# A scan pipeline on one core: the output y is closed in SBUF instead of PSUM, dt is kept doubled, two buffers and two PSUM banks change owner, and the slot table is new

## The chip, the core and the metric

The kernel runs on one core of a Trainium2 chip. The metric is the device time of one execution in microseconds (us), as the median of several runs. The engines are TensorE (PE), VectorE (DVE), ScalarE (ACT), GpSimd (POOL) and SyncE (SP), which here only issues DMAs.

## The reference, cut to what matters

The program is a chain of four residual blocks over 8 sequences of 512 tokens with 256 features: linear attention, a mixture of 8 experts, a selective state-space block, and the same mixture of experts again. The change lies in the state-space block alone:

```python
xz = x @ in_proj_w.T
xc, z = jnp.split(xz, 2, axis=-1)
u = conv1d_causal(xc, conv_w) + conv_b          # 4 taps, 512 channels
dt = jnp.clip(jax.nn.sigmoid(u @ dt_w.T + dt_b), 0.0001, 1.0)
A = -jnp.exp(A_log)                             # (512 channels, 16 states)
Bm, Cm = u @ B_w.T, u @ C_w.T
# over the 512 tokens:
dA = jnp.exp(jnp.clip(dt[:, :, None] * A, -5.0, 5.0))
state = dA * state + dt * B * u + 1e-06
y = jnp.sum(state * C, axis=-1) + D * u
out = (y * jax.nn.silu(z)) @ out_w.T
```

## The kernel before, in words

The state-space block takes each sequence (a **batch**, b = 0 to 7) by channels on the partitions and tokens along the row. The 512 channels are 4 blocks (k) of 128; there are 16 states (n). One **slot** is one pair (n, k): a scan over 512 tokens. So a batch has 64 slots, q = 4n + k, and the recurrence has 512. In each slot

- ACT makes the decay exp(dt * A) into a ring of 5 buffers (`m_decay`, L706) and one of the four chunks of the next state's input dt * B * u, token-major (`m_input`, L716);
- PE turns that input to channel-major by four 128x128 transposes into one of three PSUM banks (`m_spread`; the helper `turned`, L1263);
- DVE scans (`m_scan`, L1161): data0 is the decay in SBUF, data1 is PSUM, the result goes to a state buffer in SBUF (`m_h`, 7 of them of 4x512);
- every four slots POOL multiplies the finished state by C, broadcast over the partitions (`c_product`, L469, one instruction over 4x512 elements with both inputs in SBUF), and from the third state on issues a DMA that adds the product onto the buffer of the batch's first even or odd state (`add_on`, L478). So y arrives as two partial sums, the even and the odd chain.

Around this **main loop** each engine's instructions are placed by tables of slot numbers, written out by hand at the top of the file. PE prepares the next batch (convolution `m_conv` L1518, dt `m_dtmm` L1549, B and C, transposes of u and dt) and its gate z (`m_zmm` L1583), and projects the last batch's output (`m_out` L1593). ACT evacuates these. DVE closes the last batch: `m_skip` puts D * u into PSUM bank 4 or 5 (L1107), `m_add` adds the even and the odd chain onto it there (L1117), `m_final` multiplies by the gate into `m_sz` (L1123). It also does `m_gate` (L1098), `m_clip` and `m_weigh` (L1080, L1092), and the residual and its statistics (L1132, L1137).

Every engine runs its queue in order. PE may be three slots ahead of DVE at most:

```python
if g >= 3:
    t.wait_ge(S("m_scan"), g - 2)
```

ACT may make at most five decays ahead of the scans. A wait of one placed instruction therefore holds up all that is queued behind it, the slot's transposes or decays among it.

The parts that the change touches are `m_norm`, `m_xtcopy`, `m_uevac`, `m_thevac` on ACT; `m_clip`, `m_weigh`, `m_skip`, `m_add`, `m_final`, `m_close` on DVE; `m_turn`, `m_bcmm`, `m_zmm`, `m_out` on PE; and the store of C on SP (L375, before the loop of loads L381). At the end of a batch PE turns the normalised rows of the batch after the next (`m_turn`), into banks that z also uses, so it waits for `m_gate`.

Of the kernel before, what the change touches and what calls it, by code (L numbers as in the profile page):

```python
# [58 lines left out]
XT_AT = (60, 62)


UC_AT = (7, 15, 22, 32)
UTC_AT = (10, 18, 25, 35)
BCC_AT = 37
TH_AT = (37, 41, 47, 52)
ZTH_AT = (54, 56, 58, 60)
NORM_AT = (52, 53, 55, 57)
# [3 lines left out]
ADD_AT = ((8, 9, 16, 17), (11, 12, 18, 19))  # L71
FINAL_AT = (13, 14, 20, 21)
UPDATE_AT = (33, 49)
STAT_AT = (34, 35, 52, 54)
SKIP_AT = (44, 50, 14, 15)
CLIP_AT = (38, 42, 48, 53)
WT_AT = (41, 45, 51, 56)
BTC_AT = 40
GATE_AT = (55, 57, 59, 61)
# [22 lines left out]
Y_LAST, OUT_LAST = (4, 5, 0, 1), (2, 3, 6, 7)  # L102


def h_buffers():

    free, use = [0.0] * 7, []
    for b in range(BATCH):
        for n in range(NS):
            start = SLOTS * b + KI * n  # L110
            i = min(range(7), key=lambda j: (free[j] > start, free[j]))
            free[i] = start + 14.0 if n >= 2 else SLOTS * (b + 1) + 16.0
            use.append(i)
    return use
# [25 lines left out]
def build(nc, T):  # L140
    with ExitStack() as ctx:
# [117 lines left out]
        m_xn = [u[:, 0:CPB * D].rearrange("p (c d) -> p c d", c=CPB) for u in u_raw]  # L259
# [10 lines left out]
        m_bc = s.take(SEQ)  # L270

# [50 lines left out]
        def _(sp):  # L322
# [50 lines left out]
            for b in range(BATCH):  # L373
                sp.wait_ge(S("m_bchi"), b + 1)
                sp.dma_start(c_rows[b % 2], m_bc[NS:2 * NS, :]).then_inc(S("m_cst"), 16)  # L375
                sp.wait_ge(S("m_cst"), 16 * (b + 1))
                for n in range(NS):
# [4 lines left out]
                    if n == NS - 4 and b:  # L382
# [108 lines left out]
        def _(a):  # L491
# [103 lines left out]
            def feed(r):  # L595
# [4 lines left out]
                if r == 0:  # L600
# [6 lines left out]
                    a.activation(a_neg[:, :, :], a_neg[:, :, :], ACT.Copy, scale=-1.0).then_inc(S("m_aexp"), 1)  # L607
# [79 lines left out]
            def m_thevac(n, o):  # L687
# [3 lines left out]
                a.wait_ge(S("m_th"), KI * n + o + 1)  # L691
                a.activation(dt, dt, ACT.Copy, bias=0.5, scale=0.5).then_inc(S("m_dt0"), 1)
# [48 lines left out]
            for o in range(KI):  # L741
# [1028 lines left out]
```

## Time and profile before

| | |
|---|---|
| time, median of 3 runs | 1498.74 us (1496.77 to 1501.54) |
| the profiled execution | span 1497.7 us from its first to its last instruction; its time outside the span is not given, the median of the runs is 1.0 us above the span |
| busy over the span | PE 1367.7, ACT 953.2, DVE 1032.2, POOL 850.7 us |
| granted TensorE clock, mean | 0.950 of full |
| recurrence | first scan at 472.4 us, last at 1282 us; about 102.6 us a batch in the middle |

Busy shares are means over stages with different limits, and busy time of PE includes modelled ends, so for the recurrence one reads the stretch of one batch, and in it the distance from one scan to the next and what ended the wait before it.

### The profile page before, as it was taken

The page shows a single profiled execution, that of the slowest core. Times are in us where ns is not written, and L with a number is a line of the kernel's source. Part 1 is how long each engine was busy: PE and PEld are TensorE (multiplying, and loading weights), DVE is VectorE, ACT ScalarE, POOL GpSimd, SP SyncE. Part 2 cuts the span into 40 slices and gives each one's busy share as a digit, 9 for nine tenths or more (in the row PEclk, how much of TensorE's full clock was granted, in tenths as well). Part 3 has the DMA queues.
Part 4 walks back from the last instruction along what each step waited for, and adds up shares of the span by engine and source line. Part 5 has one row for each costly group of instructions (what it writes and reads, how often), then busy time and mean ns, then how long its engine had stood idle before and what let it go on. Part 6 is the DMA issues. An engine that isn't in the chain of part 4 may idle for free.

```text
span 1497.7 us, 22073 instructions
## 1 busy us (share of the span) xinstructions
PE 1367.7 (91%) x6962; PEld 959.9 (64%) x6962; DVE 1032.2 (69%) x1557; ACT 953.2 (64%) x1765; POOL 850.7 (57%) x413
## 2 busy tenths in 40 slices
PE   5999998999998988989989989999899878769997
PEld 3566686999644555555655655556556676559996
DVE  6666533333334899899889989998998998843332
ACT  1222221444326999998998998999989989104442
POOL 1111002555101897887888878878878878325552
PEclk9999988999999999999999999999999879959999
DMA  9200035766500797997997998979969989467662
GB/s 301 78 28 28 29 86 162 206 207 211 173 12 17 161 226 159 203 221 155 211 221 156 215 197 179 219 171 204 214 147 210 219 196 214 113 194 218 210 209 82
DMA packets 108374, 249.45 MB, mean 167 GB/s; under 512 B 19113, under 2 KB 49966, under 8 KB 94064
## 3 DMA queue, kind: packets, MB, share of 16 engines
q0 software_dynamic: 23248, 133.01, 40.9%
q1 hardware_dynamic: 74688, 113.61, 25.5%
q10 hardware_dynamic: 10336, 1.54, 0.6%
q8 instruction: 55, 0.90, 0.2%
q14 instruction: 47, 0.39, 0.1%
HBM read 116.72 MB, written 18.94 MB: 91 GB/s over the span
## 4 chain that ended last, share of the span: by engine, by line
PE 60%; DVE 12%; ACT 11%; issue 9%; DMA 4%; POOL 2%; ACTq 1%; another core or an unknown queue 0%; DVEq 0%; POOLq 0%
PE ps L1518 11%; PE ps L1263 9%; PE ps L1458 9%; PE ps L1467 9%; DVE arena L1161 4%; ACT arena L706 4%; ACT arena L716 4%; PE ps L1549 4%; PE ps L1288 4%; PE ps L1325 2%; PE ps L1383 2%; PE ps L1279 2%; PE ps L1593 2%; PE ps L1413 2%; POOL arena L469 2%
## 5 line engine op out<-in xcount | busy, mean ns | idle before, releaser
L469 POOL TENSOR_TENSOR arena<-arena 128x2048 f32<-128x2048 f32 x97 | 446.9, 4607 | 152.1 <-DVE arena L1161 143.2
L1161 DVE TENSOR_TENSOR_SCAN arena<-arena,ps 128x512 f32<-128x512 f32 x392 | 471.6, 1213 | 62.0 <-PE ps L1263 48.9
L1263 PEld LDWEIGHTS ps<-cst,arena 128*128 128x128 f32 x2428 | 308.3, 148 | 308.2 <-issue 199.0
L1263 PE MATMUL ps<-cst,arena 128*128 128x128 f32 x2428 | 379.7, 285 | 70.3 <-ACT arena L716 33.6
L706 ACT ACTIVATE arena<-arena,a_neg 128x512 f32<-128x512 f32 x512 | 367.4, 718 | 49.1 <-DVE arena L1161 37.7
L716 ACT ACTIVATE arena<-arena,m_bt 128x512 f32<-128x512 f32 x512 | 364.1, 712 | 2.8 <-DVE arena L1092 1.7
L1518 PE MATMUL ps<-arena,tapw 128*128 128x512 f32 x512 | 260.5, 609 | 0.0
L1037 DVE TENSOR_TENSOR arena<-ps,arena 128x256 f32<-128x256 f32 x78 | 33.2, 425 | 205.3 <-PE ps L1467 121.7
L437 POOL DMA_INDIRECT arena<-rows,arena x78 | 75.9, 973 | 167.0 <-DVE arena L1017 143.8
L1161 DVE TENSOR_TENSOR_SCAN x<-arena,ps 128x512 f32<-128x512 f32 x120 | 143.9, 1211 | 19.3 <-PE ps L1263 14.3
L1458 PEld LDWEIGHTS ps<-arena 128*128 128x128 f32 x1248 | 153.0, 194 | 4.5 <-ACT arena L614 0.5
L1458 PE MATMUL ps<-arena 128*128 128x128 f32 x1248 | 153.3, 277 | 0.3 <-ACT arena L614 0.3
L1467 PE MATMUL ps<-arena 128*128 x624 | 148.9, 382 | 2.6 <-ACT arena L621 2.6
L469 POOL TENSOR_TENSOR x<-x,arena 128x2048 f32<-128x2048 f32 x30 | 139.2, 4640 | 14.5 <-DVE x L1161 13.7
L614 ACT ACTIVATE arena<-ps 128x256 f32<-128x256 f32 x78 | 29.9, 385 | 161.6 <-PE ps L1263 161.0
L1549 PE MATMUL ps<-arena,dtw 128*128 128x512 f32 x256 | 129.9, 597 | 1.4 <-DVE arena L1092 1.0
L1467 PEld LDWEIGHTS ps<-arena 128*128 128x128 f32 x624 | 113.4, 192 | 15.4 <-issue 2.8
L621 ACT ACTIVATE arena<-ps,b1t 128x128 f32<-128x128 f32 x312 | 89.3, 370 | 41.1 <-issue 29.6
L1518 PEld LDWEIGHTS ps<-arena,tapw 128*128 128x128 f32 x512 | 85.5, 196 | 31.3 <-issue 30.1
L428 POOL TENSOR_TENSOR x<-x,arena 128x1024 f32 (+1 forms) x8 | 18.8, 2355 | 118.0 <-DVE arena L827 112.8
L452 POOL DMA_INDIRECT residual<-arena x39 | 39.6, 1015 | 70.4 <-DVE arena L1044 70.4
L452 POOL DMA_INDIRECT out_x<-arena x39 | 39.6, 1015 | 65.3 <-DVE arena L1044 61.4
(160 smaller groups left out, 1569.7 us busy)
## 6 DMA issues: line engine op xcount, KB each, us to landing
arena<-arena POOLq DMA_DIRECT2D x52, 1024.0 KB, 8.4
arena<-in_W SPq DMA_DIRECT2D x94, 512.0 KB, 8.2
x<-arena POOLq DMA_DIRECT2D x33, 1024.0 KB, 8.5
arena<-c_rows SPq DMA_DIRECT2D x128, 256.0 KB, 3.7
arena<-x POOLq DMA_DIRECT2D x16, 1024.0 KB, 9.1
rows<-x SPq DMA_DIRECT2D x16, 512.0 KB, 4.4
x<-x POOLq DMA_DIRECT2D x8, 1024.0 KB, 8.7
x<-residual SPq DMA_DIRECT2D x12, 512.0 KB, 5.8
```

The lines of the kernel that those rows point to most:

```text
L437: g.indirect_dma_start(out=t_x[j % XB], out_offset=None, in_=xs[r], in_offset=bass.IndirectOffsetOnAxis(ap=idx[:, j:j + 1], axis=0))\
L452: g.indirect_dma_start(out=x_mid if r == 0 else T["out"].rearrange("b s d -> (b s) d"), out_offset=bass.IndirectOffsetOnAxis(ap=idx[:, j:j ...
L469: g.tensor_tensor(h, h, m_c[i % RC].unsqueeze(1).to_broadcast([P, KI, SEQ]), ALU.mult)\
L621: last = a.activation(t_ht[par][:, k, :], ps[4 + par][:, k * P:(k + 1) * P], ACT.Relu, bias=b1t[:, row(e), k:k + 1].rearrange("p a b -> p ...
L706: a.activation(m_a[g % RA], m_dt[b % 2][:, k, :], ACT.Exp, scale=a_neg[:, k, n:n + 1])\
L716: a.activation(m_dbt[i % 2][:, c, :], m_wt[b % 2][:, c, :], ACT.Copy, bias=1e-6, scale=m_bt[b % 2][:, c, n:n + 1]).then_inc(S("m_dbt"), 1)
L1161: v.tensor_tensor_scan(out=h[:, k, :], data0=m_a[g % RA], data1=ps[SCAN_BANK[g % 3]][:, :], initial=0.0, op0=ALU.mult, op1=ALU.add).then_i ...
L1263: return t.transpose(bank, src[:, k * P:(k + 1) * P], ident)
L1458: last = t.matmul(ps[4 + par][:, h * P:(h + 1) * P], t_w1[j % WR][:, k, h * P:(h + 1) * P], t_xt[par][:, k, :], start=(k == 0), stop=(k == ...
L1467: last = t.matmul(ps[6 + par][:, 0:D], t_ht[par][:, k, :], w2[:, row(e), k, :].rearrange("p a h -> p (a h)"), start=(k == 0), stop=(k == K ...
L1518: mm = t.matmul(ps[CONV_BANK[o]][:, :], tapw[:, k, d, o * P:(o + 1) * P], m_xt[n % 2][:, d, k:k + SEQ], start=(i == 0), stop=(i == TAPS * ...
L1549: mm = t.matmul(dt_bank(n, o)[:, :], dtw[:, k, o * P:(o + 1) * P], m_u[n % 2][:, k, :], start=(k == 0), stop=(k == KI - 1))
```

## The change

1. **y is closed in SBUF.** `m_skip` computes D * u + (even chain) into the buffer of the even chain, with u and that buffer as its two inputs, both in SBUF. `m_add` adds the odd chain's buffer onto it, both in SBUF; there are 4 a batch, not 8. `m_final` reads that buffer and `m_sz`, both in SBUF. The closing moves from slots 8 to 21 (and the skips from 44 and 50) to slots 7 to 19. PSUM banks 4 and 5 are not used by it any more.
2. **dt is kept doubled.** sigmoid is 0.5 * tanh + 0.5; ACT's second pass over dt is gone, DVE's clip adds 1 and takes the maximum with 2e-4, A is halved, and `m_weigh` multiplies by 0.5.
3. **Rows are normalised through `m_bc`**, two chunks at a time, and turned chunk by chunk (`m_turn(n, c)`, two transposes each) into banks 0 and 7. `m_bc` must have been stored to DRAM first, so C's store moves ahead, to behind the 12th load of C of the batch before.
4. **z goes to banks 4 and 5**, those of the output projection; its waits change accordingly, and `m_turn` no longer waits for `m_gate`.
5. **The slot table is new** on all engines; the same numbers of PE instructions are placed.

```diff
-UC_AT = (7, 15, 22, 32)
-TH_AT = (37, 41, 47, 52)
-NORM_AT = (52, 53, 55, 57)
-ADD_AT = ((8, 9, 16, 17), (11, 12, 18, 19))
-FINAL_AT = (13, 14, 20, 21)
-SKIP_AT = (44, 50, 14, 15)
-XT_AT = (60, 62)
+XT_AT = (52, 55, 58, 59)
+UC_AT = (10, 15, 25, 32)
+TH_AT = (36, 41, 47, 52)
+NORM_AT = (48, 53, 58, 59)
+ADD_AT = (11, 12, 13, 14)
+FINAL_AT = (16, 17, 18, 19)
+SKIP_AT = (7, 8, 9, 11)
...
-XT_BANK, CONV_BANK, UT_BANK, OUT_BANK = (0, 1), (0, 1, 0, 1), (0, 1, 0, 1), (4, 5)
-BC_BANK, BT_BANK, DT_BANK, DTT_BANK, Z_BANK = 7, 7, (0, 1, 0, 1), (0, 1, 0, 1), (7, 0, 7, 1)
+XT_BANK, CONV_BANK, UT_BANK, OUT_BANK = (0, 7), (0, 1, 0, 1), (0, 1, 0, 1), (4, 5)
+BC_BANK, BT_BANK, DT_BANK, DTT_BANK, Z_BANK = 7, 7, (0, 1, 0, 1), (0, 1, 0, 1), (4, 5, 4, 5)
...
             def m_norm(n, c):
                 if c == 0:
-                    if n >= 2:
-                        a.wait_ge(S("m_y0"), KI * (n - 2) + 2)
+                    if n:
+                        a.wait_ge(S("m_cst"), 16 * n)
+                        a.wait_ge(S("m_btr"), n)
+                if c >= XN:
+                    a.wait_ge(S("m_xct"), CPB * n + c - XN + 1)
...
                 a.activation(dt, dt, ACT.Tanh, bias=mvec[:, 1, o:o + 1], scale=0.5).then_inc(S("m_th"), 1)
-                a.wait_ge(S("m_th"), KI * n + o + 1)
-                a.activation(dt, dt, ACT.Copy, bias=0.5, scale=0.5).then_inc(S("m_dt0"), 1)
...
             def m_skip(b, k):
-                v.tensor_scalar(ps[4 + k % 2][:, :], m_u[b % 2][:, k, :], mvec[:, 2, k:k + 1], None, ALU.mult)\
-                    .then_inc(S("m_y0"), 1)
+                y = m_h[H[NS * b]][:, k, :]
+                v.wait_ge(S("m_chain0"), 16 * LINKS * (b + 1))
+                v.scalar_tensor_tensor(out=y, in0=m_u[b % 2][:, k, :], scalar=mvec[:, 2, k:k + 1], in1=y,
+                                       op0=ALU.mult, op1=ALU.add).then_inc(S("m_y0"), 1)
...
-                v.tensor_tensor(ps[4 + k % 2][:, :], ps[4 + k % 2][:, :], m_h[H[NS * b + odd]][:, k, :], ALU.add)\
-                    .then_inc(S("m_add"), 1)
+                v.wait_ge(S("m_chain1"), 16 * LINKS * (b + 1))
+                v.wait_ge(S("m_y0"), KI * b + k + 1)
+                v.tensor_tensor(y, y, m_h[H[NS * b + 1]][:, k, :], ALU.add).then_inc(S("m_add"), 1)
...
-                v.scalar_tensor_tensor(out=m_sz[:, k, :], in0=ps[4 + k % 2][:, :], scalar=0.5, in1=m_sz[:, k, :],
+                v.scalar_tensor_tensor(out=m_sz[:, k, :], in0=m_h[H[NS * b]][:, k, :], scalar=0.5, in1=m_sz[:, k, :],
...
-            def m_turn(n, k):
-                if n >= 2:
-                    t.wait_ge(S("m_sz"), KI * (n - 2) + (2, 4)[k])
+            def m_turn(n, c):
+                t.wait_ge(S("m_xn"), CPB * n + c + 1)
+                if n and c == 0:
+                    t.wait_ge(S("m_btc"), n)
+                if n >= 2 and c == 0:
+                    t.wait_ge(S("m_wt"), KI * (n - 1) + 3)
...
+                    if n == C_STORE and b < BATCH - 1:
+                        store_c(b + 1)
```

How this moves instructions is shown at three places of batch 3 (line numbers after the change are those of the new file). DVE, slots 4 to 14, where batch 2 is closed. Scans are L1161 before and L1162 after; the listing gives a scan the name SCALAR_TENSOR_TENSOR. Before:

```order
L1161 SCALAR_TENSOR_TENSOR arena<-arena,ps 128x512 x4
L1161 SCALAR_TENSOR_TENSOR x<-arena,ps 128x512
L1117 TENSOR_TENSOR ps<-ps,arena 128x512
L1161 SCALAR_TENSOR_TENSOR x<-arena,ps 128x512
L1117 TENSOR_TENSOR ps<-ps,arena 128x512
L1161 SCALAR_TENSOR_TENSOR x<-arena,ps 128x512 x2
L1117 TENSOR_TENSOR ps<-ps,arena 128x512
L1161 SCALAR_TENSOR_TENSOR arena<-arena,ps 128x512
L1117 TENSOR_TENSOR ps<-ps,arena 128x512
L1161 SCALAR_TENSOR_TENSOR arena<-arena,ps 128x512
L1123 SCALAR_TENSOR_TENSOR arena<-ps,arena 128x512
```

After (L1111 is `m_skip`, L1119 `m_add`; `m_final`, L1124, follows each of the scans of slots 16 to 19):

```order
L1162 SCALAR_TENSOR_TENSOR arena<-arena,ps 128x512 x4
L1111 SCALAR_TENSOR_TENSOR arena<-arena,mvec 128x512
L1162 SCALAR_TENSOR_TENSOR x<-arena,ps 128x512
L1111 SCALAR_TENSOR_TENSOR arena<-arena,mvec 128x512
L1162 SCALAR_TENSOR_TENSOR x<-arena,ps 128x512
L1111 SCALAR_TENSOR_TENSOR arena<-arena,mvec 128x512
L1162 SCALAR_TENSOR_TENSOR x<-arena,ps 128x512 x2
L1111 SCALAR_TENSOR_TENSOR arena<-arena,mvec 128x512
L1119 TENSOR_TENSOR arena<-arena 128x512
L1162 SCALAR_TENSOR_TENSOR arena<-arena,ps 128x512
L1119 TENSOR_TENSOR arena<-arena 128x512
L1162 SCALAR_TENSOR_TENSOR arena<-arena,ps 128x512
```

The closing starts one slot sooner, right behind the scan that ends a state, and none of its instructions has `ps` (PSUM) among its operands any more.

ACT, around slot 47, where the third block of dt is made (L690 tanh, L692 the second pass). Before:

```order
L716 ACTIVATE arena<-arena,m_bt 128x512
L690 ACTIVATE ps<-ps,mvec 128x512
L692 ACTIVATE ps<-ps 128x512
L706 ACTIVATE arena<-arena,a_neg 128x512
L716 ACTIVATE arena<-arena,m_bt 128x512
```

After (L697 tanh, L665 `m_norm`):

```order
L721 ACTIVATE arena<-arena,m_bt 128x512
L697 ACTIVATE ps<-ps,mvec 128x512
L711 ACTIVATE arena<-arena,a_neg 128x512
L721 ACTIVATE arena<-arena,m_bt 128x512
L665 ACTIVATE arena<-x,nw,scales 128x256
```

The second pass is gone, and the first `m_norm` comes at slot 48, no longer at 52.

PE, slots 56 to the start of the next batch: z (L1583 before, L1577 after), the slots' transposes together with `m_turn` (L1263, L1264), then the convolution (L1518, L1521). Before:

```order
L1583 MATMUL ps<-arena,zw 128x512
L1263 MATMUL ps<-cst,arena 128x128 x4
L1583 MATMUL ps<-arena,zw 128x512
L1263 MATMUL ps<-cst,arena 128x128 x28
L1518 MATMUL ps<-arena,tapw 128x512
```

After:

```order
L1577 MATMUL ps<-arena,zw 128x512
L1264 MATMUL ps<-cst,arena 128x128 x6
L1577 MATMUL ps<-arena,zw 128x512
L1264 MATMUL ps<-cst,arena 128x128 x22
L1521 MATMUL ps<-arena,tapw 128x512
```

Before, `m_turn`'s 8 transposes stand in the last run of 28 and wait for the gates; after, the transposes of the last two chunks stand behind the last two instructions of z.

## Rows read from the trace of the kernel before

**Rows 1.** The page: busy time of each engine over the whole span.

```profile
span 1497.7 us, 22073 instructions
PE 1367.7 (91%) x6962; PEld 959.9 (64%) x6962; DVE 1032.2 (69%) x1557; ACT 953.2 (64%) x1765; POOL 850.7 (57%) x413
```

**Rows 2.** Busy time by stretch: batches 3 and 7, then slots 8 to 22 of batch 3.

```profile
core 0: us, PE busy (x) PEld busy (x) DVE busy (x) ACT busy (x) POOL busy (x), PEclk, DMA share, GB/s
775.30:879.30 104.00, 98.69 (x456) 60.22 (x455) 94.40 (x100) 96.67 (x158) 85.55 (x31) 0.96 0.88 195
1186.40:1282.80 96.40, 78.22 (x448) 64.39 (x447) 85.72 (x88) 83.16 (x141) 80.19 (x28) 0.84 0.91 209
...
787.94:813.75 25.81, 24.44 (x108) 13.52 (x106) 25.39 (x29) 22.07 (x35) 20.02 (x7) 1.00 0.65 142
```

**Rows 3.** Waits from 570 to 1180 us (batches 1 to 6): us, times, longest.

```profile
POOL arena L469 <- DVE arena L1161: 57.4, 59, 2.5
DVE arena L1161 <- PE ps L1263: 27.7, 47, 1.3
PE ps L1263 <- ACT arena L716: 17.7, 17, 1.5
PE ps L1263 <- DVE arena L1098: 9.7, 5, 2.1
PE ps L1583 <- DVE arena L1098: 2.7, 6, 1.3
```

**Rows 4.** DVE in order of time, batch 3: start, duration, instruction.

```profile
775.66 1.22 DVE L1161 TENSOR_TENSOR_SCAN x<-arena,ps 128x512 f32<-128x512 f32 x1 [1.01 <-DMA arena<-x]
...
782.75 5.12 DVE L1161 TENSOR_TENSOR_SCAN arena<-arena,ps 128x512 f32<-128x512 f32 x4
787.94 1.22 DVE L1161 TENSOR_TENSOR_SCAN x<-arena,ps 128x512 f32<-128x512 f32 x1
...
796.56 1.21 DVE L1161 TENSOR_TENSOR_SCAN arena<-arena,ps 128x512 f32<-128x512 f32 x1
797.68 0.67 DVE L1123 SCALAR_TENSOR_TENSOR arena<-ps,arena 128x512 f32<-128x512 f32 x1
798.27 1.21 DVE L1161 TENSOR_TENSOR_SCAN arena<-arena,ps 128x512 f32<-128x512 f32 x1
...
812.64 3.44 DVE L1161 TENSOR_TENSOR_SCAN arena<-arena,ps 128x512 f32<-128x512 f32 x3
```

**Rows 5.** PE in order of time: two convolution slots of batch 3.

```profile
784.71 0.60 PE L1263 MATMUL ps<-cst,arena 128*128 128x128 f32 x4
785.14 1.02 PE L1518 MATMUL ps<-arena,tapw 128*128 128x512 f32 x2
786.01 0.60 PE L1263 MATMUL ps<-cst,arena 128*128 128x128 f32 x4
```

**Rows 6.** DVE in order of time, in the attention's start.

```profile
14.03 0.17 DVE L814 TENSOR_SCALAR scales<-nw 128x4 int32<-128x4 int32 x1
14.23 2.18 DVE L816 TENSOR_TENSOR nw<-scales 128x4 f32<-128x4 f32 x1
16.45 0.16 DVE L817 SCALAR_TENSOR_TENSOR nw<-nw 128x4 f32<-128x4 f32 x1
16.64 0.16 DVE L818 SCALAR_TENSOR_TENSOR scales<-nw,scales 128x4 f32<-128x4 f32 x1
16.84 0.16 DVE L816 TENSOR_TENSOR nw<-scales 128x4 f32<-128x4 f32 x1
```

**Rows 7.** POOL in order of time, same place.

```profile
14.03 2.37 POOL L428 TENSOR_TENSOR x<-x,arena 128x1024 f32<-128x1024 f32 x1 [5.23 <-DMA arena<-in_bq]
```

**Rows 8.** POOL in order of time, batch 3, states 1 and 2.

```profile
787.95 4.54 POOL L469 TENSOR_TENSOR arena<-arena 128x2048 f32<-128x2048 f32 x1 [0.63 <-DVE arena L1161]
794.43 4.56 POOL L469 TENSOR_TENSOR x<-x,arena 128x2048 f32<-128x2048 f32 x1 [1.95 <-DVE x L1161]
```

**Rows 9.** Groups of instructions, 450 to 1300 us: busy, mean ns | idle before.

```profile
L692 ACT ACTIVATE ps<-ps 128x512 f32<-128x512 f32 x32 | 18.6, 582 | 1.0
L1117 DVE TENSOR_TENSOR ps<-ps,arena 128x512 f32<-128x512 f32 x36 | 24.3, 675 | 0.0
L1173 DVE TENSOR_TENSOR arena<-arena 128x512 f32<-128x512 f32 x4 | 2.5, 687 | 0.0
```

**Rows 10.** ACT and SP around slot 48 of batch 3, and landing of C's store (size, us).

```profile
845.08 6.42 SPq L381 DMA_DIRECT2D arena<-c_rows  x2
...
852.44 0.72 ACT L716 ACTIVATE arena<-arena,m_bt 128x512 f32<-128x512 f32 x1
...
c_rows<-arena SPq DMA_DIRECT2D x8, 32.0 KB, 5.6
```

More of the change, by code:

```diff
@@ L111, in h_buffers @@
             i = min(range(7), key=lambda j: (free[j] > start, free[j]))
-            free[i] = start + 14.0 if n >= 2 else SLOTS * (b + 1) + 16.0
+            free[i] = start + 14.0 if n >= 2 else SLOTS * (b + 1) + 20.0
             use.append(i)
@@ L372, in _, with store_c @@
                     .then_inc(S(f"ld_mid{min(b, 1)}"), 16)
-            for b in range(BATCH):
+            def store_c(b):
                 sp.wait_ge(S("m_bchi"), b + 1)
                 sp.dma_start(c_rows[b % 2], m_bc[NS:2 * NS, :]).then_inc(S("m_cst"), 16)
+            store_c(0)
+            for b in range(BATCH):
                 sp.wait_ge(S("m_cst"), 16 * (b + 1))
@@ L756, in _ @@
                 m_decay(g)
+            for c in range(XN):
+                m_norm(1, c)
+            for c in range(CPB):
+                m_input(0, c)
+            for c in range(XN, CPB):
+                m_norm(1, c)
             for k in range(KD):
                 m_xtcopy(1, k)
-            for c in range(CPB):
-                m_input(0, c)
             for b in range(BATCH):
@@ L1202, in m_close @@
             def m_close(b, q):
-                for odd in range(2):
-                    if q in ADD_AT[odd]:
-                        m_add(b, odd, ADD_AT[odd].index(q))
-                if q in FINAL_AT:
-                    m_final(b, FINAL_AT.index(q))
-                if q in SKIP_AT[2:4]:
-                    m_skip(b, SKIP_AT.index(q))
+                for k in range(KI):
+                    if q == SKIP_AT[k]:
+                        m_skip(b, k)
+                for k in range(KI):
+                    if q == ADD_AT[k]:
+                        m_add(b, k)
+                for k in range(KI):
+                    if q == FINAL_AT[k]:
+                        m_final(b, k)
             def m_all(clip):
@@ L1514, in m_conv @@
                     t.wait_ge(S("m_xtc"), KD * n + 2)
+                if o == 1 and i == 0 and n >= 2:
+                    t.wait_ge(S("m_wt"), KI * n)
                 if o >= 2 and i == 0:
@@ L1627, in m_prep @@
                     m_bturn(n)
-                for k in range(KD):
-                    if n < BATCH - 1 and q == XT_AT[k]:
-                        m_turn(n + 1, k)
+                for c in range(CPB):
+                    if n < BATCH - 1 and q == XT_AT[c]:
+                        m_turn(n + 1, c)
             def m_late(b, q):
@@ L1644, in _ @@
             t.matmul(ps[6][:, 0:1], ones, far_sum[:, :], start=True, stop=True).then_inc(S("by_ones"), 1)
-            for k in range(KD):
-                m_turn(0, k)
+            for c in range(CPB):
+                m_turn(0, c)
             for o in range(KI):
@@ L1667, in _ @@
                 m_dturn(0, o)
-                if o < KI - 1:
-                    m_turn(1, o - 1)
+            for c in range(CPB):
+                m_turn(1, c)
             for b in range(BATCH):
```

119 lines of the change are left out of this document (48 added, 71 removed).

## The prediction
> **What bounds the kernel now.** The whole-span row [rows 1] does not answer it: four engines share the span and no stage has the same limit, so I read one batch of the recurrence at a time. In batch 3 [rows 2] PE is busy 98.7 of 104.0 us, ACT 96.7, DVE 94.4, POOL 85.6: three engines are nearly full, and what is lost between them is lost where the load is uneven. The waits [rows 3] say the same. Over six batches DVE's scans wait 27.7 us for PE, PE waits 17.7 us for ACT's inputs and 12.4 us (9.7 + 2.7) for DVE's gate, and none of them is large against 610 us. POOL's 57.4 us of waiting are for scans: POOL is paced by DVE.
>
> DVE's order of time [rows 4] shows which engine sets the pace where. Four scans stand in 5.12 us, so one takes (5.12 - 1.22) / 3 = 1.30 us there. That is PE's pace, for a convolution slot repeats after 786.01 - 784.71 = 1.30 us [rows 5]. Three scans in 3.44 us make (3.44 - 1.21) / 2 = 1.11 us, DVE's own pace. From 796.56 to 798.27 a scan and one more operation take 1.71 us, so an operation costs DVE 1.71 - 1.12 = 0.59 us. Slots 0 to 7 are therefore PE's; from slot 8 to the start of slot 23 (787.94 to 812.64 + 1.11 = 813.75, 25.8 us) the closing of the last batch makes DVE the pace, busy 25.4 of 25.8 us [rows 2].
>
> **What the change does in that stretch, if nothing else happens.** DVE has 15 scans (16.7 us) and 11 operations: three of the skips, four adds, four finals; the first skip comes in slot 7 and costs 1.70 - 1.30 = 0.4 us. Eleven times 0.59 is 6.5 us. The stretch is then 16.7 + 6.5 + 0.4 = 23.6 us in place of 25.8: a gain of 2.2 us a batch.
>
> What one of the new operations costs alone I take from an addition with both inputs in SBUF, 687 ns, against 675 ns for one on PSUM [rows 9]: the same. The Trainium skill, page "VectorE: DVE Perf Modes", section "The TRN2 errata", gives a VectorE operation 58 fixed cycles from SBUF and 120 from PSUM. By it eleven operations a batch would each be 62 cycles, some 65 ns, shorter, an estimate of 5 us for seven batches. The rows show no such saving.
>
> **The wait that the change brings.** In the kernel before, no DVE operation of the main loop reads two SBUF tensors: the scan reads decay and PSUM, add and final read PSUM and SBUF. After the change all 12 operations of the closing do. What such an operation does beside POOL is shown once in this trace, in the attention's start. L816, 128x4 elements, both inputs in SBUF, takes 0.16 us at 16.84 but 2.18 us at 14.23 [rows 6]. POOL had begun its own addition of 128x1024 at 14.03 and ended it at 16.40 [rows 7]; DVE's instruction ended at 16.41. L814 beside it, with one tensor input, took 0.17 us. So I take it that an operation of DVE with two SBUF inputs stands still until a POOL operation that is under way has ended. The Trainium skill, page "SBUF — State Buffer", section "SBUF: two separate sides", goes further than one row can: the second SBUF port of DVE is shared with GpSimd under an exclusive lock, whoever starts first keeps it for the whole instruction, and the rule names operations with two SBUF inputs. By that rule the stalls below come at every closing.
>
> POOL's product is long, 4.55 us, and it starts 0.07 us behind the last scan of a state [rows 8]: the scan of slot 7 starts at 782.75 + 3 x 1.30 = 786.65 and ends at 787.87, the product starts at 787.95. So three products fall into the closing, behind slots 7, 11 and 15. Behind slot 7: the first skip is ahead of the product, one scan (1.1 us) goes beside it, then the second skip waits 4.6 - 1.1 = 3.5 us; the third finds POOL idle. Behind slot 11: the fourth skip and the first add follow each other; if POOL gets in between, the add waits 4.6 us, otherwise the next add waits 3.5 after one scan. Behind slot 15: the first final waits 3.5 us. Together 10.5 to 11.6 us of DVE a batch. The last final stands ahead of the product of slot 19.
>
> How much of it reaches the batch? Behind the standing operation on DVE's queue is the next scan; PE may make the transposes of three slots in advance and then waits, and ACT five decays. The stretch becomes 23.6 + 10.5 = 34.1 us against 25.8, which is +8.3; less some 0.4 us, since the first skip's cost lies in front of the same product: **+7.9 us** a batch. The bounds: 0 if the operations do not collide, and +13 if POOL wins at each tie (slots 7, 11 and 19: 1.1 us for each of the first two, 3.5 for the last). I take the value by the order that rows 8 show, POOL 0.07 us behind the scan.
>
> **The other parts.**
> - ACT's second pass over dt: 32 of 582 ns [rows 9], 4 a batch, 2.3 us of ACT in slots 36 to 52. There ACT is one of three engines with little room; I take 1 us of gain, between 0 and 2.3.
> - The gate's wait on PE, 12.4 us for six batches [rows 3], goes; in its place the last two turns wait for rows that ACT normalises in the same slots, 58 and 59, behind that slot's decay. I take 1 us of the 2 as gain.
> - Convolutions leave slots 16 and 20 for slots 21 and 22, where PE then has four of them at 786.01 - 785.14 = 0.87 us [rows 5], so it comes to slot 23 without a lead: I take 1 us of loss behind it, between 0 and 2.
> - C's store has to land before ACT's slot 48. The twelfth load of C is issued at 845.08, the store behind it needs 5.6 us and would land near 851; ACT comes to that place at about 853 [rows 10]. 2 us of margin: nothing, at worst 1 us a batch.
> - The start has four normalisations moved behind the first inputs, ACT's two copies less: nothing, within 2 us.
>
> **Sum.** +7.9 - 1 - 1 + 1 = 6.9, say 7 us for each of six middle batches: 42. Batch 7 closes batch 6 without preparing another; there DVE is busy 85.7 of 96.4 us [rows 2], two operations are fewer and the stalls are the same 10.5: I take +7, part of the stall filling idle time. Batch 0 closes nothing: 0. That is +49 us on a profiled span of 1497.7, which stands 1.0 us under the median of the runs: 1498.7 + 49 = **1548 us**.
>
> **The rivals.**
> 1. *The operations do not collide* (the one row has another cause, or a long operation behaves otherwise). For it: one instance only, on 4 elements. Against: it ends within 0.01 us of POOL's. Then 2.2 + 1 + 1 - 1 = 3.2 us a batch are gained, and up to 4 if ACT gives its whole share: 7 x 3.7 = 26, so 1472 us, faster.
> 2. *They collide and idle time swallows it.* DVE is idle 104.0 - 94.4 = 9.6 us a batch [rows 2], and has four operations fewer (2.4 us): 94.4 - 2.4 + 10.5 = 102.5 us is still under the batch's 104.0. It needs a DVE that never waits for PE again, but PE's lead of three slots is at most 3 x 1.3 = 3.9 us a stall and PE itself needs most of the batch. It decides if two thirds of the stalls are caught up later; then about 1500 us, no change.
> 3. *They collide and PE pays as well.* PE stands idle three times a batch while DVE does. Where PE had been idle at batches' ends the granted clock of the batch is 0.96, and 0.84 in batch 7, where PE is busy only 78.2 us [rows 2]. With the ties lost too (+13 instead of +7.9), 11 us a batch: 1498.7 + 77 = 1576 us.
>
> **How the numbers follow.** The collision as I count it, with rival 3 as its upper end: 0.78; rival 1: 0.15; rival 2: 0.07. The likeliest case has its own range, 1520 (three of seven us a batch) to 1578. Both signs together are needed for eight in ten: I go down over rival 2 to 1488 and up to 1582. A measurement of this kernel can tell about 0.3%, 4.5 us, from no change. Faster by more than that: rival 1 and a little of rival 2, 0.17. Within: 0.05. Slower: 0.78.
>
> **What would show it.** Right: in the changed profile the groups of skip, add and final have means of 1.5 to 2.5 us instead of 0.67, single ones last 4 us and end with a POOL product, three a batch; POOL's mean stays at 4.6; the stretch from slot 8 to slot 23 takes 33 to 35 us, and PE's and ACT's waits for scans grow there. Wrong: these groups stay at 0.7 us; or they are long and batches still take 102 us. ACT waiting for C's store before slot 48 would show a wait that I priced at nothing.

## The result, and the profile after

The changed kernel is **slower: 1580.38 us** (median of 4 runs, 1577.69 to 1584.43) against 1497.87 us for the kernel before (4 runs), a ratio of 1.0542 with a 95% interval of 1.0516 to 1.0568. The prediction was 1548 us in a range of 1488 to 1582: 49 us of loss were forecast, 82.5 came, and the time lies 1.6 us under the top of the range. The profiled execution, the shortest of its four, has a span of 1575.6 us against 1497.7, so 77.9 us more, and those are to be found.

DVE in order of time through the closing of batch 2 in batch 3, after the change (start, duration, instruction; L1162 is the scan, L1111 the skip, L1119 the add, L1124 the final). It answers to [rows 4]:

```profile
812.98 0.73 DVE L1111 SCALAR_TENSOR_TENSOR arena<-arena,mvec 128x512 f32<-128x512 f32 x1
813.62 1.21 DVE L1162 TENSOR_TENSOR_SCAN x<-arena,ps 128x512 f32<-128x512 f32 x1
814.75 3.90 DVE L1111 SCALAR_TENSOR_TENSOR arena<-arena,mvec 128x512 f32<-128x512 f32 x1
...
822.58 0.72 DVE L1111 SCALAR_TENSOR_TENSOR arena<-arena,mvec 128x512 f32<-128x512 f32 x1
823.23 5.02 DVE L1119 TENSOR_TENSOR arena<-arena 128x512 f32<-128x512 f32 x1
828.17 1.21 DVE L1162 TENSOR_TENSOR_SCAN arena<-arena,ps 128x512 f32<-128x512 f32 x1
...
835.55 4.13 DVE L1124 SCALAR_TENSOR_TENSOR arena<-arena 128x512 f32<-128x512 f32 x1
839.60 1.21 DVE L1162 TENSOR_TENSOR_SCAN arena<-arena,ps 128x512 f32<-128x512 f32 x1
840.73 0.66 DVE L1124 SCALAR_TENSOR_TENSOR arena<-arena 128x512 f32<-128x512 f32 x1
...
848.53 1.22 DVE L1162 TENSOR_TENSOR_SCAN arena<-arena,ps 128x512 f32<-128x512 f32 x1 [1.47 <-PE ps L1264]
851.55 6.04 DVE L1162 TENSOR_TENSOR_SCAN arena<-arena,ps 128x512 f32<-128x512 f32 x5 [1.80 <-PE ps L1264]
```

POOL in order of time in the same stretch; it answers to [rows 8]:

```profile
813.14 4.95 POOL L471 TENSOR_TENSOR arena<-arena 128x2048 f32<-128x2048 f32 x1 [0.64 <-DVE arena L1162]
822.74 4.96 POOL L471 TENSOR_TENSOR x<-x,arena 128x2048 f32<-128x2048 f32 x1 [4.64 <-DVE x L1162]
...
834.59 4.54 POOL L471 TENSOR_TENSOR arena<-arena 128x2048 f32<-128x2048 f32 x1 [5.72 <-DVE arena L1162]
```

Read the two together. The three products end at 818.09, 827.70 and 839.13; the three long DVE instructions end at 814.75 + 3.90 = 818.65, at 828.25 and at 839.68: each 0.55 us behind a product, a little less than the 0.66 us that such an instruction takes undisturbed. The other nine instructions of the closing take 0.66 to 0.73 us. So the excess of a batch is (3.90 - 0.72) + (5.02 - 0.66) + (4.13 - 0.66) = 11.0 us, in three pieces.

The groups say that every batch is like this one (450 to 1370 us; busy, mean ns of one | idle before; a view makes more than one group of a line where buffer names differ, so only 16 of the 28 instructions of each line are in the row shown). Before, an add on PSUM took 675 ns [rows 9]:

```profile
L1119 DVE TENSOR_TENSOR x<-x,arena 128x512 f32<-128x512 f32 x16 | 27.9, 1744 | 0.0
L1124 DVE SCALAR_TENSOR_TENSOR arena<-x,arena 128x512 f32<-128x512 f32 x16 | 24.4, 1526 | 0.0
L1111 DVE SCALAR_TENSOR_TENSOR x<-arena,mvec,x 128x512 f32<-128x512 f32 x16 | 24.2, 1515 | 0.0
L471 POOL TENSOR_TENSOR arena<-arena 128x2048 f32<-128x2048 f32 x97 | 456.7, 4708 | 200.2 <-DVE arena L1162 199.5 <-DMA arena<-c_rows 0.5
```

On each of the three lines exactly 7 of 28 instructions are long: 3.88 to 3.91 us among the skips, 5.00 to 5.02 among the adds, 4.12 to 4.13 among the finals. Their excess adds up to 7 x 11.0 = 77 us, and the seven batches with a closing are together 77.0 us longer. That the two are so nearly equal is partly chance: the other parts cancel, as shown below.

Busy time by stretch: batch 3 from first scan to first scan, batch 7 from its first scan to the end of its last, slots 8 to 22 of batch 3, two pieces at the end of that stretch, and the like place of batch 2. They answer to [rows 2]; the last three numbers of a row are the granted TensorE clock, the DMA share and GB/s:

```profile
800.21:915.58 115.37, 100.95 (x453) 60.32 (x452) 102.19 (x96) 94.18 (x153) 86.77 (x31) 0.93 0.78 175
1256.64:1362.61 105.97, 81.54 (x451) 65.93 (x449) 95.71 (x87) 83.28 (x142) 84.89 (x30) 0.80 0.85 196
...
813.62:851.55 37.93, 27.87 (x104) 14.66 (x103) 34.66 (x28) 21.79 (x36) 21.49 (x7) 0.87 0.44 105
...
841.20:848.00 6.80, 5.77 (x14) 2.60 (x15) 5.86 (x7) 6.04 (x11) 3.68 (x1) 0.50 0.77 160
...
848.00:851.50 3.50, 3.50 (x15) 2.01 (x14) 1.22 (x1) 1.27 (x2) 2.08 (x2) 0.99 0.29 78
...
729.00:736.00 7.00, 5.93 (x22) 2.85 (x23) 7.00 (x8) 6.24 (x11) 3.84 (x1) 1.00 0.74 154
```

The stretch of slots 8 to 22 is now 37.93 us, where it was 25.8. DVE is counted busy in 34.66 of them, but 11.0 of that is standing. PE, 24.4 of 25.8 us busy before, has 10 us without work, and when it gets its heavy slots back, from 841.2 to 848.0, the granted clock is 0.50, the 1.2 GHz level. The 1.47 us that DVE waits for PE before 848.53 are for matmuls of slot 21 made in that stretch. The 1.80 us before 851.55 are not: from 848.0 the clock is 0.99 again, and PE, with no slot in hand, has three convolutions of slot 22 to make before the next scan's input. In batch 2 the clock is 1.00 at this place, the first wait is absent and the second 0.63 us.

Waits from 570 to 1250 us (batches 1 to 6), answering to [rows 3]:

```profile
POOL arena L471 <- DVE arena L1162: 106.8, 54, 5.7
ACT arena L711 <- DVE arena L1162: 87.7, 82, 4.8
...
PE ps L1264 <- ACT arena L721: 68.0, 24, 4.7
DVE arena L1162 <- PE ps L1264: 46.5, 58, 1.8
```

The chain of a stall reads from top to bottom: POOL, the one that holds DVE up, then waits itself for DVE's scans (57.4 us before, now 106.8); ACT waits for decay buffers (longest 4.8 us); PE waits for ACT's input (17.7 before, now 68.0, longest 4.7). In batch 3 the third long instruction ends at 839.68; the scan behind it frees a decay buffer, ACT's next decay starts at 840.85 and its next input at 841.47, and PE, after 4.74 us without work, starts its transposes at 842.23.

### The profile page after: what moved, and what is told of

Its sections match the earlier page's. It is cut to its first block, busy times and chain, and to the rows that moved or that the text cites. A ratio compares the mean times of both kernels' runs of the same rounds, so it can differ in the third digit from the quotient of the medians.

```text
span 1575.6 us, 22017 instructions
## 1 busy us (share of the span) xinstructions
PE 1392.3 (88%) x6962; PEld 971.4 (62%) x6962; DVE 1090.7 (69%) x1529; ACT 937.5 (60%) x1733; POOL 858.7 (54%) x413
## 3 DMA queue, kind: packets, MB, share of 16 engines
q1 hardware_dynamic: 74688, 113.61, 23.6%
## 4 chain that ended last, share of the span: by engine, by line
PE 64%; DVE 13%; ACT 11%; issue 10%; DMA 1%; ACTq 0%; DVEq 0%; POOL 0%; POOLq 0%; SPq 0%
PE ps L1264 11%; PE ps L1521 10%; PE ps L1458 8%; PE ps L1467 8%; PE ps L1550 5%; DVE arena L1162 5%; ACT arena L721 4%; ACT arena L711 4%; PE ps L1289 3%; PE ps L1588 3%; PE ps L1383 2%; PE ps L1326 2%; PE ps L1280 2%; PE ps L1536 2%; PE ps L1413 1%
## 5 line engine op out<-in xcount | busy, mean ns | idle before, releaser
L471 POOL TENSOR_TENSOR arena<-arena 128x2048 f32<-128x2048 f32 x97 | 456.7, 4708 | 200.2 <-DVE arena L1162 199.5
L1264 PEld LDWEIGHTS ps<-cst,arena 128*128 128x128 f32 x2428 | 310.3, 150 | 360.8 <-issue 168.1
L1162 DVE TENSOR_TENSOR_SCAN arena<-arena,ps 128x512 f32<-128x512 f32 x392 | 467.1, 1209 | 74.3 <-PE ps L1264 68.7
L1264 PE MATMUL ps<-cst,arena 128*128 128x128 f32 x2428 | 387.2, 290 | 130.7 <-ACT arena L721 86.3
L1521 PE MATMUL ps<-arena,tapw 128*128 128x512 f32 x512 | 271.5, 634 | 0.7 <-ACT arena L672 0.7
L471 POOL TENSOR_TENSOR x<-x,arena 128x2048 f32<-128x2048 f32 x30 | 142.6, 4754 | 30.5 <-DVE x L1162 30.5
L1162 DVE TENSOR_TENSOR_SCAN x<-arena,ps 128x512 f32<-128x512 f32 x120 | 142.0, 1209 | 24.6 <-PE ps L1264 22.7
L623 ACT ACTIVATE arena<-ps,b1t 128x128 f32<-128x128 f32 x312 | 89.2, 369 | 37.9 <-issue 30.4
L1521 PEld LDWEIGHTS ps<-arena,tapw 128*128 128x128 f32 x512 | 88.3, 203 | 35.3 <-issue 33.4
```

The costliest lines, as they stand in the source:

```text
L471: g.tensor_tensor(h, h, m_c[i % RC].unsqueeze(1).to_broadcast([P, KI, SEQ]), ALU.mult)\
L623: last = a.activation(t_ht[par][:, k, :], ps[4 + par][:, k * P:(k + 1) * P], ACT.Relu, bias=b1t[:, row(e), k:k + 1].rearrange("p a b -> p ...
L1162: v.tensor_tensor_scan(out=h[:, k, :], data0=m_a[g % RA], data1=ps[SCAN_BANK[g % 3]][:, :], initial=0.0, op0=ALU.mult, op1=ALU.add).then_i ...
L1264: return t.transpose(bank, src[:, k * P:(k + 1) * P], ident)
L1521: mm = t.matmul(ps[CONV_BANK[o]][:, :], tapw[:, k, d, o * P:(o + 1) * P], m_xt[n % 2][:, d, k:k + SEQ], start=(i == 0), stop=(i == TAPS * ...
```

## The experiments

The theory: a DVE instruction with two SBUF inputs and a POOL product cannot run at the same time, and the second to come stands until the first has ended. The rivals: such instructions are slow for another reason; it is another part of the change; the stall is swallowed, or is multiplied by PE's clock. Each ratio below is to runs of the kernel before made beside that run; their medians lie between 1497 and 1502 us.

**e1: undo only the closing.** The changed kernel, but y is closed on PSUM banks 4 and 5 by 16 instructions as before.

```diff
-ADD_AT = (11, 12, 13, 14)
-FINAL_AT = (16, 17, 18, 19)
-SKIP_AT = (7, 8, 9, 11)
+ADD_AT = ((8, 9, 16, 17), (11, 12, 18, 19))
+FINAL_AT = (13, 14, 20, 21)
+SKIP_AT = (7, 7, 14, 15)
```

> The changed kernel with one part undone: y is closed in PSUM banks 4 and 5 again, with the old kernel's eight additions; all else (dt doubled, rows through the buffer of B and C, z in banks 4 and 5, the slot table outside the closing) stays. Port theory (a VectorE operation with two SBUF inputs stands still until a running GpSimd product has ended): every operation of the closing takes 0.67 us, slots 8 to 23 come back to 24 to 27 us from 35 to 38, and the time to 1480 to 1500 us. Table theory (the new placement makes the loss): stays above 1550 us.

Measured: 1502.54 us (10 runs) against 1500.09, ratio 1.0013 (0.9989 to 1.0038). The whole loss belongs to the closing. What is left of the change neither gains nor loses more than 0.4%; the gain that I had allowed for (1480 us at best) is not there. No closing instruction of this run is longer than 0.8 us. Slots 8 to 22 of batch 3 take 25.16 us in the view of busy time by stretch, all of it DVE:

```profile
790.00:815.16 25.16, 23.23 (x106) 12.89 (x105) 25.16 (x31) 20.40 (x33) 18.93 (x7) 1.00 0.60 142
```

**e2: the suspected instruction by itself.** The kernel before with one DVE addition of 128x4 elements, both inputs in SBUF, in slot 16 of batches 1 to 7 (its result goes to an unused corner of a small buffer); then the same in slot 18, when POOL's product has ended; then in slots 12 and 16.

```diff
+                if q == 16:
+                    v.tensor_tensor(far[:, 16 + 4 * b:20 + 4 * b], far[:, 4:8], far[:, 8:12], ALU.add)
```

> The kernel before with one tiny VectorE addition more in slot 16 of batches 1 to 7: 128x4 elements, both inputs in SBUF, of values that nobody uses. A product of GpSimd starts behind slot 15. Port theory: each takes 3.3 to 3.6 us (4.6 less one scan) in place of 0.16, and the time grows by 15 to 25 us, in a stretch that VectorE sets. Rival (the long times come from the size of the operations or from the buffers they work on): each takes 0.16 us and the time grows by 0 to 2 us.

> The kernel before with the same 128x4 addition of two SBUF inputs as in the run with slot 16, but in slot 18 of batches 1 to 7, where POOL's product (808.82 less 6.9 us earlier in the trace of before: 801.92, 4.54 long) has ended some 0.5 us before. Port theory: the addition takes 0.1 to 0.4 us, not the 2.95 us of slot 16; in total 0 to +3 us. Rival (an added instruction with its semaphores costs about 3 us on DVE wherever it stands): again 2.5 to 3 us each and about +20 us in total.

> The kernel before with the 128x4 addition in slots 12 and 16 of batches 1 to 7, both 1.5 us behind the start of a POOL product of 4.55 us. Port theory with nothing to swallow the stalls: 2 x 2.9 us per batch, twice the run with one (+21 us): +40 to +47 us, 1540 to 1547 us. Rival (idle time of DVE later in the batch swallows part, so the first stall shows more than the second): +25 to +35 us. Rival (PE at half clock behind each stall): more than +47 us.

Slot 16: 1520.91 us, ratio 1.0148 (1.0105 to 1.0191). Slot 18: 1497.72 against 1497.43, one execution. Slots 12 and 16: 1546.44, ratio 1.0316 (1.0284 to 1.0348). The group of the addition from 450 to 1370 us, in the run with slot 16:

```profile
L1205 DVE TENSOR_TENSOR far<-far 128x4 f32<-128x4 f32 x7 | 20.7, 2951 | 0.0
```

with slot 18:

```profile
L1205 DVE TENSOR_TENSOR far<-far 128x4 f32<-128x4 f32 x7 | 0.9, 135 | 0.0
```

with slots 12 and 16:

```profile
L1206 DVE TENSOR_TENSOR far<-far 128x4 f32<-128x4 f32 x14 | 41.6, 2974 | 0.0
```

An instruction of 135 ns takes 2951 ns two slots earlier. Its place decides, not its work. (I had expected 3.3 to 3.6 us: the addition comes 1.61 us behind the start of the product, later than I had worked out.) In batch 3 of the first run it and POOL's product end together, at 812.87 + 2.95 = 815.82 and 811.26 + 4.54 = 815.80. DVE in order of time:

```profile
812.87 2.95 DVE L1205 TENSOR_TENSOR far<-far 128x4 f32<-128x4 f32 x1
```

and POOL in order of time:

```profile
811.26 4.54 POOL L469 TENSOR_TENSOR arena<-arena 128x2048 f32<-128x2048 f32 x1 [1.76 <-DVE arena L1161]
```

The stalls cost what they last and a little more: 7 x 2.82 = 19.7 us of standing gave +20.8 us, 14 x 2.84 = 39.8 us gave 1546.4 - 1497.4 = +49.0 us (by the ratio's interval, 42.5 to 52.1). In sum nothing is swallowed, and two stalls a batch are not cheaper than one; 49.0 lies above the 40 to 47 us that I had expected, and its interval does not tell whether PE's clock adds to it. The sum hides two parts: with slot 16 alone, slots 8 to 32 of batches 1 to 6 are 4.7 us longer for a stall of 2.8, since DVE then waits for PE as well (0.8 to 1.1 us before slot 22), and slots 52 to 63 and 0 to 7 are together 1.4 us shorter.

**e6, e9: is it the second input?** Same place, slot 16, with other instructions of one SBUF input and an SBUF output: a multiplication by a constant, and a sum.

```diff
-                    v.tensor_tensor(far[:, 16 + 4 * b:20 + 4 * b], far[:, 4:8], far[:, 8:12], ALU.add)
+                    v.tensor_scalar(far[:, 16 + 4 * b:20 + 4 * b], far[:, 4:8], 2.0, None, ALU.mult)
```

```diff
-                    v.tensor_tensor(far[:, 16 + 4 * b:20 + 4 * b], far[:, 4:8], far[:, 8:12], ALU.add)
+                    v.tensor_reduce(far[:, 16 + 4 * b:17 + 4 * b], far[:, 4:8], AX.X, ALU.add)
```

> The kernel before with a 128x4 multiplication of ONE SBUF input by a constant, SBUF output, in slot 16 of batches 1 to 7, at the place of the addition that took 2.95 us there. If only a second SBUF input needs the shared way: 0.1 to 0.4 us each, 0 to +3 us in total. Rival: any instruction that reads and writes SBUF alone stands still beside a POOL product: 2.5 to 3 us each, about +20 us in total. (The existing row of one SBUF input, 732 ns, writes PSUM, so it does not tell.)

> The kernel before with a sum over 4 elements (one SBUF input, SBUF output, the reduce form) in slot 16 of batches 1 to 7, where a multiplication by a constant of the same size stood 2.95 us. Theory A (an instruction collides if it needs both of DVE's ways to SBUF: two inputs, or one input in a form that splits its one input over both): the reduce has no such form and takes 0.1 to 0.3 us, 0 to +3 us in total; the ten BATCH_NORM_STATS2 of the kernel before that lie inside a POOL product at 0.40 us speak for it. Theory B (any instruction with SBUF on both sides and little work collides at this place): 2.5 to 3 us each and about +20 us.

One execution each: 1520.5 us against 1497.43 for the multiplication, 1503.69 against 1502.04 for the sum. The groups, of the multiplication:

```profile
L1205 DVE TENSOR_SCALAR far<-far 128x4 f32<-128x4 f32 x7 | 20.7, 2955 | 0.0
```

and of the sum:

```profile
L1205 DVE TENSOR_REDUCE far<-far 128x1 f32<-128x4 f32 x7 | 0.9, 128 | 0.0
```

So my expectation for the multiplication was wrong, and the theory as I had stated it is too narrow: an instruction with one SBUF input can stand as well. Nor is it every instruction that leaves PSUM out: the sum does not stand, and the kernel before has ten statistics instructions, SBUF to SBUF, that lie inside a product at 0.40 us, here one of batch 7 in DVE's order of time:

```profile
1242.01 0.40 DVE L1137 BATCH_NORM_STATS2 stats<-x 128x6 f32<-128x256 f32 x1
```

and the product that it lies in, in POOL's:

```profile
1240.70 4.54 POOL L469 TENSOR_TENSOR arena<-arena 128x2048 f32<-128x2048 f32 x1 [3.16 <-DMA arena<-c_rows]
```

The Trainium skill, page "SBUF — State Buffer", section "Who interferes with whom", draws the line where these runs find it: of one-input instructions, a multiplication by a scalar with input and output in SBUF can enter a mode that uses both of VectorE's port pairs, one of them shared with GpSimd, and a reduction cannot on trn2. The times 2955 and 128 ns agree; the mode itself is not visible in a profile.

**e3: the closing moved away from the products.** All four skips behind slot 6, adds behind slot 10, finals behind slot 14: each before the slot whose scan releases a product.

```diff
-ADD_AT = (11, 12, 13, 14)
-FINAL_AT = (16, 17, 18, 19)
-SKIP_AT = (7, 8, 9, 11)
+ADD_AT = (10, 10, 10, 10)
+FINAL_AT = (14, 14, 14, 14)
+SKIP_AT = (6, 6, 6, 6)
```

> The changed kernel with the same twelve operations of the closing in other slots: all four skips in slot 6, all four additions in slot 10, all four finals in slot 14, the third slot of a state, when GpSimd's product of the state before has nearly ended. Port theory: the first operation of each four waits at most 1.3 us, the others nothing, and of 11 us standing still a batch 0 to 4 are left: 1490 to 1525 us. Table or buffer theory: the operations stay as long as they were and the time stays within 15 us of 1580.

Measured: 1529.69 us, ratio 1.0222 (1.0188 to 1.0257), 5 us above what I had allowed. The places are not as free as I took them for. In batch 3 the four adds of a closing take 3.71 us in a row, in DVE's order of time:

```profile
798.59 3.71 DVE L1119 TENSOR_TENSOR arena<-arena 128x512 f32<-128x512 f32 x4
```

and the product beside them, in POOL's:

```profile
795.42 4.53 POOL L471 TENSOR_TENSOR arena<-arena 128x2048 f32<-128x2048 f32 x1 [3.75 <-DVE arena L1162]
```

Three scans behind its release, at 798.59, the product has 1.36 us to go. The first add of the four waits for it (1.91 us instead of 0.66), the finals likewise, the skips 0.65 us: 3.1 us a batch instead of 11.0. These stalls are some 21 of the 29.6 us that this run is slower. Scans and product both need 4.5 us for four slots, so a gap without a product is only as long as what DVE does beside its scans, and a closing can't be put into one whole.

**e4: shorter products.** The changed kernel with POOL's product as four instructions of 512 elements.

```diff
-                g.tensor_tensor(h, h, m_c[i % RC].unsqueeze(1).to_broadcast([P, KI, SEQ]), ALU.mult)\
-                    .then_inc(S("m_cp"), 1)
+                for k in range(KI):
+                    last = g.tensor_tensor(h[:, k, :], h[:, k, :], m_c[i % RC], ALU.mult)
+                last.then_inc(S("m_cp"), 1)
```

> The changed kernel with GpSimd's product of a state given as four instructions of 512 elements in place of one of 2048. Port theory: an operation waits for one quarter at most (1.2 us), if it gets the port before the next quarter: 1510 to 1540 us, longest operation of the closing 1.9 us; if GpSimd's next quarter goes first each time, no change. Rival: the operations take as long as before, about 1580 us.

Measured: 1514.62 us, ratio 1.0125 (1.0085 to 1.0164): of the 5.4% that the change lost, 4.2 are back, some 62 us, though POOL itself became slower: the 97 products of the first group take 530.0 us, 5.5 each, where they took 456.7, 4.7 each. (The four pieces of a product overlap in the trace, so their mean of 1578 ns can't be added up.) Its groups from 450 to 1370 us:

```profile
L472 POOL TENSOR_TENSOR arena<-arena 128x512 f32<-128x512 f32 x388 | 530.0, 1578 | 96.5 <-DVE arena L1163 94.2 <-DMA arena<-c_rows 2.2
L1112 DVE SCALAR_TENSOR_TENSOR x<-arena,mvec,x 128x512 f32<-128x512 f32 x16 | 18.3, 1147 | 0.0
L1120 DVE TENSOR_TENSOR x<-x,arena 128x512 f32<-128x512 f32 x16 | 14.3, 893 | 0.0
L1125 DVE SCALAR_TENSOR_TENSOR arena<-x,arena 128x512 f32<-128x512 f32 x16 | 11.4, 712 | 0.0
```

Busy time in slots 8 to 22 of batch 3, 25.53 us, 12.4 less than in the changed kernel, at a granted clock of 1.00:

```profile
792.38:817.91 25.53, 23.41 (x104) 12.68 (x103) 24.90 (x28) 21.22 (x35) 24.31 (x17) 1.00 0.53 130
```

**e5: the doubled step size alone.** The kernel before with ACT's second pass over dt left out in the way of the change.

```diff
-                a.wait_ge(S("m_th"), KI * n + o + 1)
-                a.activation(dt, dt, ACT.Copy, bias=0.5, scale=0.5).then_inc(S("m_dt0"), 1)
```

> The kernel before with the step size kept doubled and nothing else of the change: four ACT copies of 0.58 us less per batch, the factor 0.5 folded into a DVE instruction of the same size. Theory (ACT paces slots 33 to 52 in part, row of stretch 42 to 52 15.40 us before and 14.49 after): -0.9 us per batch, -5 to -8 us in total, 1492 to 1496 us. Rival (the 0.9 us of that stretch comes from other places of the slot table, and PE paces it): -0 to -2 us.

Measured: 1499.5 us (12 runs) against 1497.43, ratio 1.0007 (0.9987 to 1.0027). The rival holds: slots 42 to 51 take 15.40 us as before, so ACT did not set their pace.

**e10, e11: a gain where the change sought it.** DVE paces slots 8 to 22, so an instruction fewer there is worth its time, if nothing collides. ACT is busy only 22.1 of 25.8 us there [rows 2]. In the kernel before, the third and the fourth skip go to ACT, PSUM output as before; e10 has the doubled step size too, e11 not.

```diff
-ADD_AT = ((8, 9, 16, 17), (11, 12, 18, 19))
-SKIP_AT = (44, 50, 14, 15)
+ADD_AT = ((8, 9, 17, 18), (11, 12, 19, 20))
+SKIP_AT = (44, 50, 15, 16)
...
+            def m_skip(b, k):
+                a.wait_ge(S("m_y"), KI * b + k - 1)
+                a.wait_ge(S("m_u"), KI * b + k + 1)
+                a.activation(ps[4 + k % 2][:, :], m_u[b % 2][:, k, :], ACT.Copy, scale=mvec[:, 2, k:k + 1])\
+                    .then_inc(S("m_y0"), 1)
```

> The kernel before with the step size kept doubled, and the skips of the third and fourth tile of a closing made by ACT (PSUM output, same value) instead of DVE: two DVE instructions of 0.73 us less in the stretch of slots 8 to 22, two ACT instructions of some 0.65 us more, which ACT, busy 22.1 of 25.8 us there, has room for; the adds behind them one slot later. DVE paces that stretch: expected 24.5 us in place of 25.83, -1.3 us per batch, about -8 us in total, 1487 to 1493 us. Rival (PE, busy 24.4 of the 25.8 us there, becomes the pace, or ACT's wait for the final of the tile before holds up its decays): the stretch stays at 25.3 to 26 us, total within 3 us of no change.

> The kernel before with the two skips made by ACT and the adds one slot later, and the step size not doubled: what of the 1.3% that both together gave belongs to the two skips. Theory: DVE's 1.3 us less in slots 8 to 22, 24.5 in place of 25.83 us, seven times, gives -8 to -12 us (1488 to 1492 us) and the doubled step size another 4 to 8 us where ACT prepares the next batch (slots 52 to 63). Rival: the two skips alone give all of it, -16 to -20 us, and the doubled step size nothing, as when it was made alone.

Measured: e10 1482.97 us against 1502.04, ratio 0.9873 (0.9839 to 0.9907); e11 1485.77 against 1500.34, ratio 0.9912 (0.9890 to 0.9935). Both beat both kernels. Slots 8 to 22 of batch 3 in e10, busy time by stretch, are what I had worked out, and PE is now as full as DVE there:

```profile
785.93:810.45 24.52, 24.16 (x107) 13.50 (x106) 24.10 (x27) 22.93 (x37) 20.59 (x7) 1.00 0.65 151
```

The total gain of e10 is larger than the 8 us that I expected: batches 1 to 6 are 98.7 to 100.9 us long where they were 101.6 to 103.0, 1.3 us of it in this stretch, the rest in slots 52 to 63 and 0 to 7. The 14.6 us of e11 lie between the theory's 8 to 12 and the rival's 16 to 20, so neither is borne out. What the doubled step size adds lies within the two intervals; it is not settled.

## Why the prediction was right, and where its sum was off

**The wait that the change brings** is right in mechanism, place and number: three a batch, at the second skip, an add and the first final, each ending with a product. Behind slot 11, which I had left open, it was the case of 4.6 us: the product is there from 822.74, while the fourth skip runs, and the add comes 0.49 us later. It measured 4.36, the other two 3.18 and 3.47. Eleven us a batch stand against the 10.5 taken. Here whichever started first went first, and behind slots 7 and 19 that was DVE, 0.16 us ahead of the product. One reading of the prediction does not carry: L814, with one input, started at 14.03 together with POOL's instruction and not behind it [rows 6, rows 7], so it did not show that one input is safe; e6 shows that it need not be.

**The stretch without stalls, 23.6 us**, came out right, in part by luck: 23.6 plus the three stalls and the two waits for PE, 1.47 and 1.80, is 37.9; measured 37.93. In e4 23.6, its leftover stalls of some 1.3 and one wait of 0.63 make 25.5; measured 25.53. But 0.4 of the 23.6 was the first skip, which lies ahead of the stretch; the scans and operations inside it were worked out at 23.2.

**The mis-sized term is the stretch, +7.9 us a batch: it measured +10.7** (36.54 in place of 25.83, mean of batches 1 to 6), and the step that failed is the assumption that nothing comes on top of the stalls. Of the 2.8 us, 0.5 is the add's longer stall and 0.4 the scans and operations themselves. The other 1.9 are DVE's waits for PE, from 0.63 us in batches 2 and 6 to 3.39 in batch 4:
- 1.4 of them stand before the scan of slot 23, 0.63 to 1.80 us each. This is the cost of the four convolutions in slots 21 and 22, which the prediction had, at +1, but behind that scan. The half clock isn't needed for it: in e3 the same wait is 1.79 us at a granted clock of 1.00.
- 0.5 stands before the scan of slot 22, 1.47 and 1.60 us in batches 3 and 4. In batch 3 that is where PE works at the half clock after standing idle.

Rival 3, which I had as the upper end, named PE's idle time and clock, and its 1576 us are nearest to the result. That nearness is chance: it priced only lost ties, of which only slot 11's came, and gave PE nothing; and its own terms, 13 - 1 - 1 + 1, make 12 us a batch and 1583 us, not 11 and 1576.

**The other parts**, as means of batches 1 to 6:
- Behind slot 23 I took +1. Its cause showed before that scan, as said; slots 23 to 32 measured +0.3 and slots 33 to 41 +0.4, the latter in e1 too.
- Gate and ACT, -1 each: slots 42 to 63 measured -1.7 together. By e5 ACT's part is not among them in slots 42 to 51, so -2 came out nearly right for a reason that was only in part the one given. In e5's slots 52 to 63 0.8 us are gone, but so they are in e2 with slot 16, which keeps the second pass; what does it is open. In the runs' times nothing of it is seen: e1 keeps all these parts, and the 1.7, at a ratio of 1.0013; its slots 0 to 7 take as much back.
- Slots 0 to 7 I took at nothing: 13.5 us after, 11.9 before, +1.6. Of it 0.5 is the first skip (slot 7 takes 1.78 us, before 1.30), which I had counted in the stretch. The rest, 1.1, lies in the first two slots. It doesn't come from the stalls alone: e1, which has none, has about half of it. Which moved instruction brings it was not tried.
- C's store: nothing, as taken. No row shows ACT waiting for it.
- Batch 7: +9.5, taken as +7. Batch 0, the start and the tail: -2.6, +6.0 and -2.5, so nearly nothing. The start is not the change's: e3 and e4, with the same start, have their first scan at 470.7, not at 478.5.

The middle batch then measures +11.2 against 6.9, six of them +67.5 and batch 7 +9.5: 77 where I had 49.

**Rival 1** (no collision, 1472 us) falls by e2 and by the groups. **Rival 2** (idle time swallows it) falls by e8: 14 stalls cost no less each than 7.

**The fixed cost from SBUF and PSUM.** Undisturbed, an add on SBUF takes 0.66 us after the change and took 0.675 on PSUM [rows 9], so the 65 ns that the prediction worked out from the Trainium skill, page "VectorE: DVE Perf Modes", section "The TRN2 errata", are not seen here either: 15 ns at most. The final, whose output was in SBUF before and after, took 0.666 us with an input from PSUM and takes 0.659 us with SBUF alone.

## What to carry to other kernels

Before an intermediate result moves from PSUM to SBUF, ask which DVE instructions lose their PSUM operand by it, and what POOL runs beside them; on a DVE-paced stretch a collision costs the rest of POOL's instruction, and DVE's queue waits with it. The number of instructions saved (four of 0.59 us a batch) says little against that (three of 3.2 to 4.4). If it can't be avoided, shorten POOL's instruction, which here left 1.25% of the 5.4%; better, take work off the full engine without changing where its operands lie, as ACT's two skips do.

## What was not expected of the hardware

- One SBUF input is enough: a multiplication of 128x4 elements by a constant stood 2955 ns, a sum of the same elements 128 ns, at the same place.
- POOL waits for DVE too: products that begin while a skip runs take 4.95 and 4.96 us, the one that begins on a free DVE 4.54.
- Splitting the product is no sure help. In two of seven batches of e4 (1 and 7), two products followed each other on POOL without a gap, and one skip stood through five of its pieces or more, 6.37 and 7.35 us; in the others no wait was over 1.1 us. The first come did not go first here: the skip of batch 1 starts 0.60 us ahead of the next product's first piece, and all four go before it. In batch 1, DVE in order of time:

```profile
579.93 6.37 DVE L1112 SCALAR_TENSOR_TENSOR arena<-arena,mvec 128x512 f32<-128x512 f32 x1
```

  and POOL in order of time:

```profile
575.58 5.30 POOL L472 TENSOR_TENSOR x<-x,arena 128x512 f32<-128x512 f32 x4
580.53 5.20 POOL L472 TENSOR_TENSOR arena<-arena 128x512 f32<-128x512 f32 x4
```

  Why DVE gets in behind the first piece in one batch and behind the last in another, no run here shows.
